# Router weights held in four quarters of the array, token-list products spread, gather one tile ahead

### What does this kernel compute?

```python
def _layer(x):                      # x: (4, 512, 512) behind both attentions
    x = _layernorm(x)
    shared = silu(x @ Ws_gate) * (x @ Ws_up) @ Ws_down          # 704 wide
    scores = softmax(x @ W_router, axis=-1)                     # 512 -> 8 experts
    topk_vals, topk_idx = lax.top_k(scores, 2)
    combine = einsum('bsk,bske->bse', topk_vals, one_hot(topk_idx, 8))
    h = silu(einsum('td,edh->eth', xf, We_gate)) * einsum('td,edh->eth', xf, We_up)   # 352 wide
    y_all = einsum('eth,ehd->etd', h, We_down)
    return einsum('etd,te->td', y_all, combine) + shared
```

### What was edited?

The router's weights are padded from 8 to 32 columns. Each feature part of them is held in 32 columns of the array, and the tokens move: four products of 512 columns, each into another 32 partitions of one bank. ScalarE copies this bank, TensorE transposes it in four blocks, and VectorE adds the four parts of each token. The 32 products of the token lists stand at eight places, four each, in place of all at one. The gather goes to a new buffer, from which GpSimd copies a tile to the old one; so the gather of tile j+1 is issued once tile j has been copied.

```diff
-            def router(p, t):
-
-                if t == 0:
-                    pe.wait_ge(norm3.copied, p * TT + TT)
+            def router(p):
+
+                pe.wait_ge(norm3.copied, p * TT + TT)
                 for c in range(CC):
-                    last = nc.tensor.matmul(ps[:, X_BANK, t * EXPERTS:(t + 1) * EXPERTS],
-                                            xn_xT[:, t, c, :], wr_sb[:, c, :],
-                                            start=(c == 0), stop=(c == CC - 1))
-                if t == TT - 1:
-                    last.then_inc(r_mm, 1)
+                    last = nc.tensor.matmul(ps[c * HDIM:(c + 1) * HDIM, X_BANK, :], wr_sb[:, c, :], xn_xT[:, :, c, :],
+                                            start=True, stop=True, skip_group_check=True)
+                last.then_inc(r_mm, 1)
+
+            def turn_router(p):
+
+                pe.wait_ge(r_copied, p + 1)
+                for t in range(TT):
+                    last = nc.tensor.transpose(ps[:, X_BANK, t * P:(t + 1) * P], logits_sb(p)[:, t * P:(t + 1) * P], ident[:])
+                last.then_inc(r_turned, 1)
...
+                    if since in when["router_copy"]:
+                        act.wait_ge(r_mm, p + 1)
+                        if p < BATCHES - 1:
+                            act.wait_ge(xn3_stored, 16 * (p + 1))
+                        nc.scalar.copy(logits_sb(p), ps[:, X_BANK, :]).then_inc(r_copied, 1)
...
+                parts = ps[:, X_BANK, :].rearrange("p (t c f) -> p t f c", t=TT, c=CC)[:, :, 0:EXPERTS, :]
                 if part == 0:
-                    dve.wait_ge(r_mm, b + 1)
-                    link(nc.vector.tensor_reduce(r_m[:], logits, AX_X, ALU.max))
-                    nc.vector.tensor_tensor(r_t[:], logits, wide(r_m[:]), ALU.subtract).then_inc(r_shift, 1)
+                    dve.wait_ge(r_turned, b + 1)
+                    link(nc.vector.tensor_reduce(r_lg[:], parts, AX_X, ALU.add))
+                    link(nc.vector.tensor_reduce(r_m[:], r_lg[:], AX_X, ALU.max))
+                    nc.vector.tensor_tensor(r_t[:], r_lg[:], wide(r_m[:]), ALU.subtract).then_inc(r_shift, 1)
...
-                if place == TABLE_PLACE:
-                    pe.wait_ge(columns_made, 2)
-                    for i in range(2 * TILES):
-                        if i % LANE_PART == 0:
-                            pe.wait_ge(lanes_made, i // LANE_PART + 1)
+                for part in tiles_at(place, 0, TABLE_PLACES):
+                    pe.wait_ge(columns_made, 1 + part * LANE_PART // TILES)
+                    pe.wait_ge(lanes_made, part + 1)
+                    for i in range(part * LANE_PART, (part + 1) * LANE_PART):
                         last = nc.tensor.matmul(ps[:, COUNT_BANK, 2 * P:2 * P + SLOT_COLS], in_lane[:, i, :],
                                                 in_column[:, i, :], start=(i == 0), stop=(i == 2 * TILES - 1))
...
                 nc.gpsimd.tensor_copy(table_cur[:], table[:, bass.ds(j, 1)]).then_inc(cur_copied, 1)
                 pool.wait_ge(cur_copied, j + 1)
+                if not isinstance(j, int) or j:
+                    pool.wait_ge(routed.x_loaded, j)
                 pass_wait(pool)
-                pool.indirect_dma_start(out=routed.x[:], out_offset=None, in_=xn3_d,
+                pool.indirect_dma_start(out=arrived[:], out_offset=None, in_=xn3_d,
                                         in_offset=bass.IndirectOffsetOnAxis(ap=table_cur[:, 0:1], axis=0))\
-                    .then_inc(routed.x_loaded, 16)
+                    .then_inc(x_arrived, 16)
+
+            def hand_over(j):
+
+                pool.wait_ge(x_arrived, j * 16 + 16)
+                if not isinstance(j, int) or j:
+                    pool.wait_ge(routed.x_turned, j)
+                pass_wait(pool)
+                nc.gpsimd.tensor_copy(routed.x[:], arrived[:]).then_inc(routed.x_loaded, 1)
 
             gather(0)
+            hand_over(0)
+            gather(1)
             total = pool.value_load(first_i[0:1, EXPERTS:EXPERTS + 1], min_val=EXPERTS * LEAST, max_val=ROUTED_TILES)
-            with pool.Fori(0, total) as j:
-                pool.wait_ge(routed.x_turned, j + 1)
-                pass_wait(pool)
+            with pool.Fori(1, total) as j:
+                hand_over(j)
                 gather(j + 1)
+            hand_over(total)
...
-                pe.wait_ge(path.x_loaded, j * 16 + 16)
+                pe.wait_ge(path.x_loaded, j + 1)
```

More of the change, by code:

```diff
@@ L85 @@
     third_stats=(47, 51, 55, 58), third_variance=(59,), third_scale=(60, 60, 60, 63), third_turn=(61, 61, 62, 65),
-    third_copy=(61, 62, 63, 64), store_mixed=(59,), store=(63,), store_turned=(67,), router=(67, 67, 69, 69), route=(70, 72, 87))
+    third_copy=(61, 62, 63, 64), store_mixed=(59,), store=(63,), store_turned=(67,), router=(67,), router_copy=(68,), router_turn=(69,), route=(70, 72, 87))
 LAST_CROSS = dict(
@@ L94 @@
     third_stats=(36, 38, 40, 42), third_variance=(43,), third_scale=(45, 45, 46, 46), third_turn=(47, 47, 48, 48),
-    third_copy=(47, 48, 48, 49), store_mixed=(), router=(50, 50, 51, 51), route=(52, 53, 54))
+    third_copy=(47, 48, 48, 49), store_mixed=(), router=(50,), router_copy=(50,), router_turn=(52,), route=(52, 53, 54))
 def build(nc, x, ctxT, waT, wpT, wqT, wkT, bq, bk, wr, we, cosT, sinT, out):
@@ L173, in build @@
         wk_sb = sb("wk_sb", [P, CTX // P, P])
-        wr_sb = sb("wr_sb", [P, CC, EXPERTS])
+        wr_sb = sb("wr_sb", [P, CC, HDIM])
         bias_sb = sb("bias_sb", [P, 2])
@@ L204, in build @@
         r_t = sb("r_t", [P, TT, EXPERTS])
+        r_lg = sb("r_lg", [P, TT, EXPERTS])
         r_m = sb("r_m", [P, TT])
@@ L220, in build, with logits_sb @@
         wp_sb = attT
+        def logits_sb(p):
+            return attT[:, 0, :] if p == BATCHES - 1 else xn[:, 0, :]
         def value_tile(b, t):
@@ L301, in build @@
         routed = Path("routed", 4, 1)
+        arrived = sb("arrived", [P, DIM])
         ps = stack.enter_context(nc.psum_tensor("ps", [P, 8, 512], F32))
@@ L357, in build @@
         LANE_PLACES = (33, 34, 35, 35, 36, 36, 37, 37)
-        TABLE_PLACE = 38
+        TABLE_PLACES = (36, 36, 37, 37, 38, 38, 39, 39)
         LAG, STORE_LAG = 2, 5
@@ L460, in build @@
         r_mm = sem("r_mm")
+        r_copied = sem("r_copied")
+        r_turned = sem("r_turned")
         r_link = sem("r_link")
@@ L478, in build @@
         cur_copied = sem("cur_copied")
+        x_arrived = sem("x_arrived")
         y_stored = sem("y_stored")
@@ L493, in build @@
         STACK = 2 * 3 * 16
-        ROUTER_LINKS = 19
+        ROUTER_LINKS = 20
         def weight_chunks(gu, d):
@@ L1297, in cross @@
                         turn_third(p, t)
-                    for t in tiles_at(since, 0, when["router"]):
-                        router(p, t)
+                    if since in when["router"]:
+                        router(p)
+                    if since in when["router_turn"]:
+                        turn_router(p)
             def attend(place):
@@ L1392, in _ @@
                         .then_inc(count_mm, 1)
-                if place == TABLE_PLACE:
-                    pe.wait_ge(columns_made, 2)
-                    for i in range(2 * TILES):
-                        if i % LANE_PART == 0:
-                            pe.wait_ge(lanes_made, i // LANE_PART + 1)
+                for part in tiles_at(place, 0, TABLE_PLACES):
+                    pe.wait_ge(columns_made, 1 + part * LANE_PART // TILES)
+                    pe.wait_ge(lanes_made, part + 1)
+                    for i in range(part * LANE_PART, (part + 1) * LANE_PART):
                         last = nc.tensor.matmul(ps[:, COUNT_BANK, 2 * P:2 * P + SLOT_COLS], in_lane[:, i, :],
                                                 in_column[:, i, :], start=(i == 0), stop=(i == 2 * TILES - 1))
-                    last.then_inc(table_mm, 1)
+                    if part == len(TABLE_PLACES) - 1:
+                        last.then_inc(table_mm, 1)
                 j, step = shared_step(place)
@@ L1589, in route @@
             def route(b, part):
-                count = [(0, 1, 11)[part]]
+                count = [(0, 2, 12)[part]]
                 def link(ins):
@@ L1598, in wide @@
                     return m.unsqueeze(2).to_broadcast([P, TT, EXPERTS])
-                logits = ps[:, X_BANK, 0:TT * EXPERTS].rearrange("p (t e) -> p t e", e=EXPERTS)
+                parts = ps[:, X_BANK, :].rearrange("p (t c f) -> p t f c", t=TT, c=CC)[:, :, 0:EXPERTS, :]
                 if part == 0:
-                    dve.wait_ge(r_mm, b + 1)
-                    link(nc.vector.tensor_reduce(r_m[:], logits, AX_X, ALU.max))
-                    nc.vector.tensor_tensor(r_t[:], logits, wide(r_m[:]), ALU.subtract).then_inc(r_shift, 1)
+                    dve.wait_ge(r_turned, b + 1)
+                    link(nc.vector.tensor_reduce(r_lg[:], parts, AX_X, ALU.add))
+                    link(nc.vector.tensor_reduce(r_m[:], r_lg[:], AX_X, ALU.max))
```

(5 more changed lines are left out.)

### What did one profiled run look like?

The page is one execution under the profiler, slowest core; times in us unless marked ns, Lnnn a source line. Parts: engine busy times, 40 slices in busy tenths (PEclk is TensorE's granted clock), DMA queues, the critical chain, the costliest instruction groups (busy, mean ns, idle before and its releaser), DMA issues.

```text
span 1028.3 us, 18243 instructions
## 1 busy us (share of the span) xinstructions
PE 975.6 (95%) x6186; PEld 783.0 (76%) x6186; DVE 613.8 (60%) x1621; ACT 485.9 (47%) x1274; POOL 183.3 (18%) x209
## 2 busy tenths in 40 slices
PE   8988999999999999998999999999899999999998
PEld 6457666767676776765776889888888889899997
DVE  5698777776876767867354674432442444334565
ACT  1568665656656666568512411333343344332221
POOL 3222211221111211100000010111121111113342
PEclk9999999999999999999999999999999999999999
DMA  9665844458424574285500312824424452424564
GB/s 241 107 104 76 155 89 63 63 100 241 76 36 63 103 209 69 43 201 191 198 11 22 112 33 78 290 87 151 160 88 141 146 163 83 147 72 134 170 194 148
DMA packets 69835, 124.88 MB, mean 121 GB/s; under 512 B 6336, under 2 KB 22720, under 8 KB 69760
## 3 DMA queue, kind: packets, MB, share of 16 engines
q1 hardware_dynamic: 63296, 104.76, 41.1%
q0 software_dynamic: 5600, 18.35, 6.0%
q10 hardware_dynamic: 864, 0.79, 0.5%
HBM read 70.14 MB, written 28.57 MB: 96 GB/s over the span
## 4 chain that ended last, share of the span: by engine, by line
PE 77%; DMA 9%; DVE 7%; issue 3%; ACT 2%; POOL 1%; SPq 0%; DVEq 0%; POOLq 0%; ACTq 0%
PE ps L1347 22%; PE ps L1357 12%; PE ps L1113 7%; DMA routed_x<-xn_d,table_cur 5%; PE ps L1262 5%; PE ps L1165 5%; PE ps L1204 5%; PE ps L1152 3%; PE ps L1138 3%; PE ps L1188 3%; DMA ks<-rope_a 2%; PE ps L1365 2%; PE ps L1335 2%; PE ps L1054 2%; PE ps L1224 2%
## 5 line engine op out<-in xcount | busy, mean ns | idle before, releaser
L1520 DVE CUSTOM_DVE_ANT_0 probs<-ps,mask 128x128 f32<-128x128 f32 (+3 forms) x256 | 122.6, 486 | 70.8 <-PE ps L1152 39.8
L864 ACT COPY probsT<-ps 128x128 f32<-128x128 f32 (+3 forms) x256 | 108.5, 425 | 114.9 <-PE ps L1165 71.8
L856 ACT ACTIVATE probs<-probs,nb 128x128 f32<-128x128 f32 (+3 forms) x256 | 146.3, 572 | 23.4 <-DVE nb L1525 22.9
L1152 PE MATMUL ps<-ks,qs 96*128 96x256 f32 (+2 forms) x256 | 128.3, 505 | 13.1 <-DVE mx L1520 10.7
L1165 PE MATMUL ps<-ident,probs 128*128 128x128 f32 x640 | 113.8, 277 | 2.3 <-ACT probsT L864 2.1
L965 ACT ACTIVATE sg<-ps 128x352 f32<-128x352 f32 x69 | 32.0, 464 | 170.8 <-PE ps L1347 170.7
L1804 DVE TENSOR_TENSOR hidden<-sg,ps 128x352 f32<-128x352 f32 x69 | 35.8, 519 | 110.1 <-ACT sg L965 110.0
L1165 PEld LDWEIGHTS ps<-ident,probs 128*128 128x128 f32 x640 | 79.6, 142 | 28.6 <-issue 19.4
L1357 PE MATMUL ps<-d_hi,h_hi 128*128 128x512 f32 (+1 forms) x207 | 88.2, 426 | 1.3 <-DVE h_lo L1808 1.3
L1152 PEld LDWEIGHTS ps<-ks,qs 96*128 96x128 f32 x256 | 49.0, 192 | 48.4 <-DVE mx L1520 22.5
L1808 DVE TENSOR_TENSOR h_lo<-ps,h_hi 128x384 fp32r<-128x384 f32 x69 | 38.4, 557 | 77.3 <-ACT h_hi L969 76.8
(11 more groups left out here) (187 smaller groups left out, 2078.7 us busy)
## 6 DMA issues: line engine op xcount, KB each, us to landing
gu_raw<-in_we SPq DMA_DIRECT2D x10, 1408.0 KB, 6.7
y_d<-y_sb SPq DMA_DIRECT2D x37, 256.0 KB, 2.5
shared_x<-xT_d SPq DMA_DIRECT2D x32, 256.0 KB, 2.8
qs<-rope_b SPq DMA_DIRECT2D x30, 256.0 KB, 5.7
ks<-rope_b SPq DMA_DIRECT2D x30, 256.0 KB, 5.2
d_raw<-in_we SPq DMA_DIRECT2D x10, 512.0 KB, 8.2
attT<-in_wpT SPq DMA_DIRECT2D x4, 1024.0 KB, 8.1
acc<-in_x SPq DMA_DIRECT2D x4, 1024.0 KB, 10.4
```

Of the source, the lines that this page charges most:

```text
L856: nc.scalar.activation(pr, pr, ACT.Exp, bias=nb[:, n % 2, h:h + 1], scale=SCALE, accum_out=sums[:, n % 2, h:h + 1]).then_inc(exp_done, 1)
L864: nc.scalar.copy(probsT[n % 2][:, h, 0:w], ps[:, T_BANK + h % 2, 0:w]).then_inc(pT_done, 1)
L1152: nc.tensor.matmul(ps[:, S_BANK + h % 2, 0:w], stacks[G % 2][0][:, h, i * P:(i + 1) * P], stacks[G % 2][1][:, h, 0:w], start=True, stop=Tr ...
L1520: nc.vector.tensor_tensor_reduce(probs[n % TT][:, h, 0:w], ps[:, S_BANK + h % 2, 0:w], mask[:, TOKENS - w:], 1.0, LOWEST, ALU.add, ALU.max ...
```

### What were the times without the change?

| what | before |
|---|---|
| time, median of 3 | 1032.44 us (1032.37 to 1033.8) |
| profiled execution, its own time | 1030.51 us |
| its span | 1028.3 us |
| TensorE matmul busy (PE) | 975.6 us, 95% |
| VectorE busy (DVE) | 613.8 us, 60% |
| ScalarE busy (ACT) | 485.9 us, 47% |
| GpSimd busy (POOL) | 183.3 us, 18% |
| granted clock of TensorE | 0.988 of full speed |
| chain that ended last, TensorE | 77% |
| chain that ended last, DMA | 9% |

### What was expected?

TensorE was taken to set the pace in both touched stretches, the routed stage and the router. From 1032.4 us, 12 us for the gather and 7 us for the router came off and 1 us was added: 1014 us, range 1008 to 1022 us.

### Did it help?

The edit saved 2.2% of the run time.

The changed kernel took 1009.19 us (median of 4, 1008.59 to 1009.9), the kernel before 1032.4 us beside it (median of 4): a ratio of 0.9777, 95% interval 0.9759 to 0.9794, or 23.2 us less. On another chip the ratio was 0.9769 (0.9735 to 0.9804). The profiled execution took 1009.63 us.

The account below looks back on a forecast made before the run.

Parts of the forecast that it names:

- 6 us net for the router: Router: quarter-array products save about 1.8 us per batch, 7 us for four, with 1 us taken off.
- the gather's term: Routed stage: gathering one tile earlier wins back about 12 of the 14 us TensorE waits.
- The step that took back 12 us: Routed stage: with a second buffer even the slow gather has about 13 us; about 12 of 14 us back.
- a margin of about a microsecond: Routed stage, worst tile: what is left after the slow gather and a GpSimd copy priced near 1.21 us.
- 1 us off for the copy and the sum in between: Router: ScalarE's copy and VectorE's extra sum lie between products and result; 1 us deducted from the 7 us saving.
- The spread products save nothing: Token-list products: spread out they are the same work, so they save nothing.
- The strongest way to slower: Routed stage: 3 us GpSimd copy beside VectorE, cycle 7.6 against 6.71 us, kernel about 1044 us; slower given 0.04.

Follow-up runs that it names:

- the whole: The changed kernel with no edit, run again on another chip beside the kernel before: 1008.36 us, ratio 0.9769 (0.9735 to 0.9804).

### Why was the prediction right?

Forecast were 1014 us, in a range of 1008 to 1022 us, from 12 us for the gather, 6 us net for the router and nothing for the spread token-list products: 18 us in all. Measured were 1009.2 us against 1032.4 us, 23.2 us less. Direction and main cause held. The profiles, whose spans differ by 20.7 us, give 14.9 us to the gather, about 4 us to the router and about 2 us to the spread; the profiled execution of the kernel before was 1.9 us faster than its median. So the gather's term was too small, the router's too large and the spread's missing, and that the sum still lies within the range is partly luck, since these errors offset each other in part.

**The main cause is the gather one tile ahead.** With it alone the kernel took 1015.57 us against 1031.63 us, 16.1 us less by these medians and 13.4 us (9.9 to 17.0) by the ratio of the runs. No run took the gather alone out of the whole; if the parts add up, the 24.0 us of the whole on that chip less the 5.8 and 3.0 us of the other parts leave 15.2 us. Before, TensorE waited 14.0 us in 8 places for rows that were gathered while a coming expert's weights were loading. With those loads cut to a sliver and the old gather kept, the waits fell to 1.1 us in one place, behind a 3 MB store, so it is the loads that made the other gathers slow. The change does not make them faster (up to 8.3 us before they land); it starts them a tile earlier, and now GpSimd waits for them (7.56 us for one of them) and TensorE does not. The Trainium skill, "DMA: Bandwidth & Descriptors", section "Queues, rings and completion order", says that each DMA engine takes turns between the queues that have work for it; this fits the runs, which show the landing times but not the turns.

**The step that took back 12 us was right for the idle time and forgot what stands behind it.** TensorE's idle time in the routed stage fell from 16.0 to 4.0 us, 12.0 us; the other 2.8 us by which the stage shrank (272.5 to 257.65 us, 14.9 us in all) are busy time. The reason given for less than 14 us was wrong: the forecast priced GpSimd's copy of 512 columns by a product of that size, 1.21 us, and feared a margin of about a microsecond. The copy takes 0.61 us, each tile lies copied at least 3.5 us before TensorE transposes it, and all waits for gathers are gone; instead short waits for VectorE grew, from 0.2 to 1.7 us for the hidden tile in this stage. The busy time is the clock's: before, TensorE waited 2.27 us for a gather at 705 us and then ran its nine products down in 3.42 us instead of 2.10 us, since the granted clock fell to 0.57 of full speed in the next 4 us, that is to its lower level of 1.2 GHz for most of them. Of the profile before, the products behind that wait and the same products of the next tile (start, us), then the two stretches (TensorE's busy time is the second number behind the times, the clock the third from the end):

```profile
707.92 3.42 PE ps L1357 x9
...
716.18 2.10 PE ps L1357 x9
...
704.00:708.00 4.00, 1.73 (x13) 1.40 (x12) 0.52 (x1) 0.50 (x2) 0.00 (x0) 1.00 0.82 278
708.00:712.00 4.00, 4.00 (x14) 3.20 (x13) 0.69 (x1) 1.09 (x3) 1.15 (x2) 0.57 0.23 66
```

The profile before has two such drops in the routed stage, worth 1.7 us each by the clock, 3.4 us together and so enough for the 2.8 us; no profile of a kernel with the gather ahead has one there. The Trainium skill, "TensorE: Matmul & The Clock Gate", part on the clock gate, says that the array's clock drops to half when it has been idle; the trace agrees, in that these drops, in the three profiled kernels whose TensorE waits for slow gathers, come with waits of 1.9 to 2.6 us, though not every such wait is followed by one (2.32 us at 775 us before was not). It does not agree where the clock fell behind a burst without idle time, as told for the spread products below; there the measurement decides.

**The router's products were forecast well, its worth too high.** The forecast priced eight products in quarter arrays from neighbours in the same form at 1.15 us, and they take 1.06 us. With all four parts in the same quarter the products took 3.62 us and the kernel 1016.26 us, against 1008.36 us of the change on that chip. The gain is the quarters working at once, 3.4 times as fast here; the Trainium skill, "TensorEngine Tiling (Array Packing)", section "Theoretical Speedup", gives up to 4 times for 32 columns, and the trace agrees to that extent. Of the net 6 us forecast (7 us saved, 1 us off for the copy and the sum in between), putting the old router back into the changed kernel showed 6.5 us of busy time saved and 2.2 us of idle time added ahead of the routed stage, 4.3 us net. The 1 us for what lies in between was too little: one of the new waits alone is 1.75 us, at 583 us, for the hidden tile that VectorE makes, where the kernel with the old router waits 0.6 us at most. By the measured times that kernel took 5.8 us more, near the 6 forecast, but its mean granted clock was lower too (0.9934 against 0.9950), which is worth 1.6 us. In the kernel before, the new router alone brought 3.1 us (0.6 to 5.5), which holds the 4 us of the profiles; waits for gathers were still in that kernel, and its profiled execution lost more to the clock behind them (clock 0.97 in the routed stage) than the router had saved.

**"The spread products save nothing" was the step that failed.** It counted work, and the work is the same. With the 32 products in one burst again the changed kernel took 1011.32 us, 3.0 us more than the whole beside it. Behind the burst of 3.5 us the products with gate and up run at the lower clock (pairs in 0.79 us, not 0.48), 0.63 of full speed over 4 us, which with the 0.94 of the 4 us before is 1.7 us lost; with the products spread in groups the clock stays at 1.00. That accounts for somewhat more than half of the 3.0 us; the mean granted clock of the timed runs, 0.9922 against 0.9950, is worth 2.8 us, so most of the rest is the clock too, at places that were not traced. Alone, in the kernel before, the spread brought nothing (ratio 1.0018, 0.9999 to 1.0037). Why it pays only with the gather ahead is open; the profile of that kernel has no drop at this place but four behind waits for gathers in the routed stage, where the profile before has two, and the scatter of the kernel before, 1027 to 1038 us, is wider than the effect.

**The strongest way to slower**, a GpSimd copy of 3 us that would make each tile wait, did not come: 0.61 us. (Its own terms give a little more than the 1044 us named: 0.9 us on each of 37 tiles, added to 1014 us, is 1047 us.)

### What carries over to other kernels?

Where a gather's buffer comes free just in time for the usual landing, look for the places where a bulk load runs beside it; one more buffer, filled by a spare engine, hid the slow landings here without touching the loads (14.0 us of waits to none). A product with few columns to give was cheaper here with the narrow operand held and its contraction parts side by side in the array (1.06 us against 3.4 us), but the copy, the transposes and the sum behind it took 2.2 us back in waits. Price a wait of TensorE, and a long burst of narrow products, with the clock that may be lost behind it (1.7 us for each drop here), and compare kernels over several executions, since these drops differ from one to the next.
